# Scores and transposed scores in pairs of slots, probabilities times V in threes, and the banks divided anew

### What does this kernel compute?

```python
h = _L0_tok_ref(turns, poly_coeffs, pos_table, ln_gamma, ln_beta, x)   # gather, polynomial, layernorm
h = h + _L0_attn_ref(_layernorm(h, axis=-1), ...)
h = h + _L0_ffn_ref(_layernorm(h, axis=-1), ...)                       # 4 experts, top 1
...
        # attention: x is 64 x 128 x 192, H = 12 heads, HD = 16
        q1, k1, v1 = _qkv(x, W_qkv1)
        q2, k2, v2 = _qkv(x, W_qkv2)
        attn1 = jax.nn.softmax(jnp.einsum('bhnd,bhmd->bhnm', q1, k1) * scale, axis=-1)
        attn2 = jax.nn.softmax(jnp.einsum('bhnd,bhmd->bhnm', q2, k2) * scale, axis=-1)
        lam = (lambda_1 - lambda_2 + LAMBDA_INIT)[None, :, None, None]
        diff_attn = attn1 - lam * attn2
        out = jnp.einsum('bhnm,bhmd->bhnd', diff_attn, v1)
        out = out.transpose(0, 2, 1, 3).reshape(B, N, C)
        ...
        out = (o32 * rms * norm_w).astype(out.dtype)
        return out @ W_proj + b_proj
```

### What does the change do?

TensorE walks the slots two at a time. It issues the scores of two chunks, interleaved into the two score banks, then the transposed scores of two chunks into two transposed banks (one before), each pair after one wait for the older pair's readers. The products of probabilities and V are issued for three chunks in a row, four times in a step (`PV_PLAN`, `weighted`). The second transposed bank is taken from `misc`, which has three banks now; the small results RK and GL lie beside those of F2 and KP in one bank, so E1 waits for RK and h1 for GL as well. There are six probability buffers in place of four, the transposed scores come one slot later, and the tasks of all engines are placed anew (the ACT, DVE and POOL plans are left out below, as is the move of `m0` and `m1` behind the maxima in a VectorE slot, and the new names of the banks at their readers).

```diff
-TBANKS, OBANKS = 1, 1
-LAG_S, LAG_T, LAG_PV = 6, 17, 19
-
-
-
-PE_PLAN = {"F5b": (0, 1), "F1": (0, 3), "NM0": (1, -1), "F6a": (1, 1), "RK": (1, -5), "F6b": (2, 1), "KO1": (2, -2),
-           "KT": (3, -3), "F2": (3, 3), "KO2": (5, -2), "KG": (5, -4), "KPa": (5, -3), "Va": (6, 1),
-           "KPb": (6, -3), "F3": (7, 2), "NM1": (8, -1), "Vb": (8, 1), "KO3": (9, -2), "GL": (9, -4), "F4a": (9, 2),
-           "F4b": (10, 2), "KO0": (10, -1), "F5a": (11, 2)}
...
+PROBS = 6
+PV_PLAN = {0: (10, -1), 1: (0, -2), 2: (4, -2), 3: (6, -2)}
+PE_PLAN = {"F1": (0, 3), "KO0": (1, -2), "NM0": (1, -1), "F2": (2, 3), "RK": (2, -5), "F6a": (2, 1), "F6b": (3, 1),
+           "KO1": (3, -2), "KT": (4, -3), "KG": (5, -4), "Va": (5, 1), "Vb": (5, 1), "KO2": (6, -2), "NM1": (7, -1),
+           "F3": (7, 2), "KO3": (8, -2), "KPa": (8, -3), "KPb": (8, -3), "GL": (9, -4), "F4a": (9, 2), "F4b": (9, 2),
+           "F5a": (10, 2), "F5b": (11, 2)}
...
-MISC = 4
-BANK_OF = {"F1": 1, "NM0": 3, "NM1": 3, "F6": 0, "RK": 1, "KT": 2, "KO1": 3, "F2": 1, "KO2": 2, "KG": 0, "KP": 3, "V": 1,
-           "F3": 0, "KO3": 2, "GL": 3, "F4": 0, "F5": 2, "KO0": 3}
+MISC = 3
+BANK_OF = {"F1": 1, "KO0": 2, "NM0": 0, "F2": 1, "RK": 1, "F6": 2, "KO1": 0, "KT": 1, "KG": 2, "V": 0, "KO2": 1, "NM1": 0,
+           "F3": 2, "KO3": 0, "KP": 2, "GL": 2, "F4": 1, "F5": 0}
+
+BESIDE = {"RK": "F2", "GL": "KP"}
+ASIDE = GB * D
...
-        t_bank = [bank(f"t_bank{c}") for c in range(TBANKS)]
-        o_bank = [bank(f"o_bank{c}") for c in range(OBANKS)]
+        t_bank = [bank(f"t_bank{c}") for c in range(2)]
+        o_bank = bank("o_bank")
         misc = [bank(f"misc{c}") for c in range(MISC)]
 
-        u_bank, y_bank = s_bank + t_bank + misc[2:3], o_bank + misc[3:4]
+        u_bank, y_bank = s_bank + t_bank, [o_bank, misc[2]]
...
+                base = base_name(name)
+                if name.endswith("b"):
+                    return misc[BANK_OF[base]]
+                partner = BESIDE.get(base)
+                if partner and at.active(PE_PLAN[partner if partner in PE_PLAN else partner + "a"][1]):
+                    return misc[BANK_OF[base]][:, ASIDE:]
                 n = PE_TASKS.index(name)
-                if name.endswith("b"):
-                    return misc[BANK_OF[base_name(name)]]
                 order = [(at, t) for t in PE_TASKS[:n]][::-1] + [(at.before(), t) for t in PE_TASKS[::-1]]
...
                 for at_, t in order:
-                    if BANK_OF[base_name(t)] == BANK_OF[base_name(name)] and at_.active(PE_PLAN[t][1]):
-                        sem_name, per, nth = READ_BY[base_name(t)]
+                    last_ = base_name(t)
+                    if BANK_OF[last_] == BANK_OF[base] and at_.active(PE_PLAN[t][1]):
+                        sem_name, per, nth = READ_BY[last_]
                         ge(pe, S[sem_name], at_.val(PE_PLAN[t][1], per, nth))
-                        break
-                return misc[BANK_OF[base_name(name)]]
+                        if last_ not in BESIDE:
+                            break
+                return misc[BANK_OF[base]] if not partner else misc[BANK_OF[base]][:, ASIDE:]
...
-                    pe.wait_ge(S["setup_dve"], 1)
-                for slot in range(SLOTS):
+                for slot in range(0, SLOTS, 2):
                     off, k = chunk_of(slot, LAG_S)
-                    off_t, k_t = chunk_of(slot, LAG_T)
-                    scores, turned = at.active(off), at.active(off_t)
-                    if scores:
+                    if at.active(off):
                         if k == 0:
                             ge(pe, ops_in[at.par(off)], at.turned(off, 12 * 16))
-                        ge(pe, S["s_used"], at.val(off, NCH, k - 1))
-                    if turned:
-                        if k_t % CH == 0:
-                            ge(pe, nm_in[k_t // CH][at.par(off_t)], at.turned(off_t, 32))
-                        ge(pe, S["p_ready"], at.val(off_t, NCH, k_t + 1 - TBANKS))
-                    for i in range(4):
-
-                        if scores:
-                            rows, p, n = head_of(k, i, HD * 3)
-                            mm = pe.matmul(s_bank[k % 2][:, i * P:i * P + P], Qs[at.par(off)][rows, p, n],
-                                           Ks[at.par(off)][rows, p, n], start=True, stop=True)
-                            if i == 3:
-                                mm.then_inc(S["s_ready"], 1)
-                        if turned:
-                            rows, p, n = head_of(k_t, i, HD * 3 + 1)
-                            mm = pe.matmul(t_bank[k_t % TBANKS][:, i * P:i * P + P], Ks[at.par(off_t)][rows, p, n],
-                                           Qs[at.par(off_t)][rows, p, n], start=True, stop=True)
-                            if i == 3:
-                                mm.then_inc(S["t_ready"], 1)
-                    off, k = chunk_of(slot, LAG_PV)
+                        ge(pe, S["s_used"], at.val(off, NCH, k))
+                        for i in range(4):
+                            for a in range(2):
+
+                                rows, p, n = head_of(k + a, i, HD * 3)
+                                mm = pe.matmul(s_bank[a][:, i * P:i * P + P], Qs[at.par(off)][rows, p, n],
+                                               Ks[at.par(off)][rows, p, n], start=True, stop=True)
+                                if i == 3:
+                                    mm.then_inc(S["s_ready"], 1)
+                    off, k = chunk_of(slot, LAG_T)
                     if at.active(off):
-
-                        c, b, cc = at.par(off), k // CH, k % CH
-                        w = k // 3
-                        if k == 0:
-                            ge(pe, S["v_set"], at.val(off, 1, 1))
-                        if cc == 3:
-                            ge(pe, S["vl_set"], at.val(off, GB, b + 1))
-                        if k % 3 == 0:
-                            ge(pe, S["o_set"], at.val(off, 4, w + 1 - OBANKS))
-                        ge(pe, S["p_ready"], at.val(off, NCH, k + 1))
-                        for j in range(4):
-                            head = (4 * cc + j) % HEADS
-                            mm = pe.matmul(o_bank[w % OBANKS][32 * j:32 * j + HD + 1, (cc % 3) * P:(cc % 3) * P + P],
-                                           (Vx if w % 2 == 0 else Vl)[c][:, b, head, :], probs[k % 4][:, j * P:j * P + P],
-                                           start=True, stop=True)
-                        mm.then_inc(S["pv_done"], 1)
+                        if k % CH == 0:
+                            ge(pe, nm_in[k // CH][at.par(off)], at.turned(off, 32))
+                        ge(pe, S["p_ready"], at.val(off, NCH, k))
+                        for i in range(4):
+                            for a in range(2):
+
+                                rows, p, n = head_of(k + a, i, HD * 3 + 1)
+                                mm = pe.matmul(t_bank[a][:, i * P:i * P + P], Ks[at.par(off)][rows, p, n],
+                                               Qs[at.par(off)][rows, p, n], start=True, stop=True)
+                                if i == 3:
+                                    mm.then_inc(S["t_ready"], 1)
+                    for w in range(4):
+                        if PV_PLAN[w][0] == slot and at.active(PV_PLAN[w][1]):
+                            weighted(at, w, PV_PLAN[w][1])
                     for name in PE_TASKS:
-                        if PE_PLAN[name][0] == slot:
+                        if slot <= PE_PLAN[name][0] < slot + 2:
                             task(at, name)
...
+            def weighted(at, w, off):
+
+                c, b = at.par(off), w // 2
+                if w == 0:
+                    if at.const + off == 0:
+                        pe.wait_ge(S["setup_dve"], 1)
+                    ge(pe, S["v_set"], at.val(off, 1, 1))
+                if w % 2 == 1:
+                    ge(pe, S["vl_set"], at.val(off, GB, b + 1))
+                ge(pe, S["o_set"], at.val(off, 4, w))
+                for k in range(3 * w, 3 * w + 3):
+                    ge(pe, S["p_ready"], at.val(off, NCH, k + 1))
+                    for j in range(4):
+                        head = (4 * (k % CH) + j) % HEADS
+                        mm = pe.matmul(o_bank[32 * j:32 * j + HD + 1, (k % 3) * P:(k % 3) * P + P],
+                                       (Vx if w % 2 == 0 else Vl)[c][:, b, head, :], probs[k % PROBS][:, j * P:j * P + P],
+                                       start=True, stop=True)
+                    mm.then_inc(S["pv_done"], 1)
...
-                        ge(act, S["pv_done"], at.val(off, NCH, k - 3))
-                        nc.scalar.activation(probs[k % 4][:, :], t_bank[k % TBANKS][:, :], ACT.Exp, scale=SCALE)\
+                        ge(act, S["pv_done"], at.val(off, NCH, k + 1 - PROBS))
+                        nc.scalar.activation(probs[k % PROBS][:, :], t_bank[k % 2][:, :], ACT.Exp, scale=SCALE)\
```

(53 more changed lines are left out.)

### What does the profiler show before the change?

How to read it: one execution, slowest core, us unless ns; L and a number is a source line. 1 busy time by engine, 2 the same in 40 slices (tenths; PEclk the granted TensorE clock), 3 DMA queues, 4 the chain that set the end, 5 groups by cost and what they waited for, 6 DMA issues and landing times.

```text
span 1039.5 us, 35428 instructions
## 1 busy us (share of the span) xinstructions
PE 887.2 (85%) x11866; PEld 616.5 (59%) x11867; DVE 769.2 (74%) x2202; ACT 652.1 (63%) x1409; POOL 593.3 (57%) x1054
## 2 busy tenths in 40 slices
PE   0669899999999889999999989877619999999995
PEld 0445566666655556555656556544308788887784
DVE  2557789899989888988898898874475666666663
ACT  0326788778877778787778777764625445444441
POOL 5564678788777777777877785422431223223322
PEclk9957999999999999999999999985558999999998
DMA  3274655756666657666666756537142222222220
GB/s 80 58 96 101 110 102 120 139 111 111 136 114 118 115 118 120 116 117 132 110 115 123 136 111 102 130 75 212 55 140 76 75 92 92 79 86 93 83 82 9
DMA packets 157317, 108.85 MB, mean 105 GB/s; under 512 B 17652, under 2 KB 146790, under 8 KB 157174
## 3 DMA queue, kind: packets, MB, share of 16 engines
q1 hardware_dynamic: 141554, 79.94, 39.9%
q0 software_dynamic: 9504, 19.68, 6.1%
q10 hardware_dynamic: 6116, 7.36, 2.5%
HBM read 59.91 MB, written 47.20 MB: 103 GB/s over the span
## 4 chain that ended last, share of the span: by engine, by line
PE 59%; DVE 21%; issue 10%; DMA 3%; POOL 3%; ACT 2%; SPq 1%; ACTq 0%; DVEq 0%; POOLq 0%
PE s_bank L770 7%; PE o_bank L794 7%; PE misc L707 6%; PE s_bank L832 6%; DVE nm L1136 6%; PE misc L671 5%; PE o_bank L844 5%; PE misc L844 5%; PE misc L663 4%; PE misc L723 4%; DVE bst L1105 3%; PE t_bank L832 3%; PE misc L832 3%; DVE qkl L1266 2%; PE misc L693 2%
## 5 line engine op out<-in xcount | busy, mean ns | idle before, releaser
L914 ACT ACTIVATE probs<-t_bank 128x512 f32<-128x512 f32 x384 | 228.0, 594 | 123.4 <-PE t_bank L776 115.4
L1136 DVE TENSOR_REDUCE nm<-s_bank 128x4 f16<-128x512 f32 x384 | 260.4, 678 | 44.1 <-PE s_bank L770 33.0
L770 PE MATMUL s_bank<-Ks_all,Qs_all 48*128 48x128 f16 x1536 | 153.9, 222 | 43.0 <-DVE nm L1136 20.2
L625 POOL DMA_INDIRECT out_dram<-xn,tokens x70 | 72.8, 1040 | 188.8 <-DVE xn L1385 177.5
L776 PE MATMUL t_bank<-Qs_all,Ks_all 49*128 49x128 f16 x1536 | 165.0, 225 | 3.8 <-DMA Qs_all<-nmT 3.4
L707 PE MATMUL misc<-xT,wqkv 128*128 128x256 f16 x960 | 146.3, 288 | 14.9 <-DVE qkl L1266 11.7
L770 PEld LDWEIGHTS s_bank<-Ks_all,Qs_all 48*128 48x128 f16 x1536 | 92.6, 96 | 111.9 <-issue 56.4
L707 PEld LDWEIGHTS misc<-xT,wqkv 128*128 128x128 f16 x960 | 83.2, 102 | 59.1 <-issue 26.9
L776 PEld LDWEIGHTS t_bank<-Qs_all,Ks_all 49*128 49x128 f16 x1536 | 92.3, 96 | 7.2 <-DMA Qs_all<-nmT 3.8
L855 ACT ACTIVATE xT<-misc 128x768 f16<-128x768 f16 x50 | 40.6, 811 | 89.0 <-PE misc L663 62.5
L575 POOL DMA_INDIRECT turn<-in_L_tok_turns_dram,idx x64 | 65.2, 1019 | 34.8 <-POOL idx L570 25.1
(11 more groups left out here) (180 smaller groups left out, 2001.8 us busy)
## 6 DMA issues: line engine op xcount, KB each, us to landing
Qs_all<-qk_dram SPq DMA_DIRECT2D x192, 96.0 KB
Ks_all<-qk_dram SPq DMA_DIRECT2D x192, 96.0 KB
row<-routed SPq DMA_DIRECT2D x35, 400.0 KB, 3.1
qk_dram<-qkh SPq DMA_DIRECT2D x32, 256.0 KB
qk_dram<-qkl SPq DMA_DIRECT2D x32, 256.0 KB
qk_dram<-qkh SPq DMA_DIRECT2D x32, 128.0 KB, 1.9
qk_dram<-qkl SPq DMA_DIRECT2D x32, 128.0 KB, 2.7
hb<-in_L_ffn_W_dram ACTq DMA_DIRECT2D x1, 2304.0 KB, 22.1
```

Of the source, the lines that this page charges most:

```text
L770: mm = pe.matmul(s_bank[k % 2][:, i * P:i * P + P], Qs[at.par(off)][rows, p, n], Ks[at.par(off)][rows, p, n], start=True, stop=True)
L914: nc.scalar.activation(probs[k % 4][:, :], t_bank[k % TBANKS][:, :], ACT.Exp, scale=SCALE)\
L1136: V.tensor_reduce(nm[at.par(off)][:, b, k % 2, 4 * (cc // 2):4 * (cc // 2) + 4], s_bank[k % 2][:, :].rearrange("n (i m) -> n i m", i=4), A ...
```

### What were the times without the change?

| | before |
|---|---|
| time, median of 3 | 1042.95 us |
| profiled execution | 1041.22 us, span 1039.5 us |
| PE matmul busy | 887.2 us (85%) |
| DVE busy | 769.2 us (74%) |
| ACT busy | 652.1 us (63%) |
| POOL busy | 593.3 us (57%) |
| first stage in full flow, by the slices | about 100 to 700 us |
| second stage | about 760 to 1035 us |

### What was expected?

The prediction took TensorE to bound the first stage, with VectorE close behind. Of 45 us in saved turns most would not arrive: steps 0.6 us shorter save 19 us over 32 steps, giving 1024 us, range 998 to 1050.

### Faster or slower?

Run time went up by 4.2%.

The kernel takes 1087.61 us after the change (median of 4 runs, 1083.90 to 1088.49) against 1042.59 us before (median of 4): a ratio of 1.0425, with an interval from 1.0395 to 1.0456. That is 45.0 us lost. The forecast was 1024 us, with a range that ended at 1050.

A forecast was written before the change was run, and what follows sets the result against it.

The forecast's parts named there:

- the turns: First stage, TensorE: switches between kinds of matmul, about 0.10 us each; fewer of them saves 1.4 us of TensorE a step.
- the step of 19.6 us: First stage: the step expected after the change, 0.6 us shorter than 20.2, so 32 steps save 19 us.
- the sum: First stage: busy time in a step after the change, 16.8 us on TensorE against an unchanged 17.4 on VectorE.
- the way to the other side: First stage: strongest case for a slowdown, pair wait plus banks handed on later, 1056 us; slower had chance 0.24.
- the pair wait: First stage: both score banks read before refilling empties VectorE's queue six times a step, about 0.3 us each, 1.8 us.
- the banks as such: First stage: three misc banks hold more claims back, and banks handed on later cost some more; no separate size given.

### Why was the prediction wrong?

**The main cause** is the order of work on POOL, which the prediction did not look at. Along with one bank fewer for small results, the change placed the routing tasks one slot later: VectorE casts the numbers of the rows that a group's tokens go to (its slots) in slot 5 of the step, and POOL scatters by them in slot 5, still ahead of its part of xs, the normalized input of a younger group. POOL takes its work in order, so in the step looked at it stood idle for 2.54 us in front of the scatter, scattered for 2.4 us, and only then did xs, whose input had been complete for 3.7 us. TensorE's transposes of xs (F3) wait for it, ScalarE's copy xT waits for them, the projections F4 wait for xT and the output projection KP for the bank that xT empties, VectorE waits for these and for the scores behind them, and its slots of the next group come after. This ring sets a step of 22.1 us at the full clock, against 20.0 before. With the later cast and scatter put alone into the kernel before it took 1080.70 us against 1042.33, that is 38.4 us more, where the whole change costs 45.0. With the scatter alone moved behind xs in the changed kernel it took 1064.85 us in place of 1087.61, which gives back 22.8 of the 45.0. So the ring is shown from both sides, but the two sizes differ: taking it out leaves half of the loss.

The Trainium skill (PSUM — Partial Sum Buffer, Engine vs sequencer instructions) says that the queues of ScalarE, VectorE and GpSimdE are strict FIFO. The trace agrees: xs began 0.02 us after the second scatter ended, 3.71 us after its input.

**Right: the turns.** The prediction put a turn from one kind of matmul to the next at 0.10 us and the saving at 1.4 us in a step, 45 us over 32 steps. By the starts in the trace after, six pairs of blocks save 0.09 us each and four threes 0.27 each, 1.6 us in a step, and TensorE's busy time fell by 51.2 us (887.2 to 836.0). The Trainium skill (TensorEngine Tiling (Array Packing), Key Properties) says that a change of the tiling mode drains TensorE; the 0.64 us of two blocks that fell to 0.55, and the 1.05 of three that fell to 0.78, fit that, but no run here separates the drain from another cost of the turn.

**Wrong: the step of 19.6 us.** This is the step of the sum that failed. The prediction had 16.8 us of TensorE and 17.4 of VectorE busy in a step, and expected 19.6 us, 0.6 less than before and 2.2 above the larger sum, without saying which waits these 2.2 us are. It measured 22.2 us at the full clock. The kernel's step is not set by either sum but by rings of waits through four engines in fixed order, and the change rewrote that order. With the products in threes alone, TensorE was busy 14 us less in 300, and the kernel took about 1% longer (0.5 to 1.4): a saving on TensorE need not shorten the step. And POOL, busy for only 209.6 us in 300 before, has no term in the sum, while its order of work cost most.

**Small: the way to the other side.** The prediction named the pair wait, VectorE's queue running empty because both score banks must be read first, and put 1056 us to it, 13 more than before. The wait did grow, from 11.1 to 27.4 us of TensorE in 300. But with the slots walked one at a time it vanished, and the kernel still took 1076.91 and 1089.05 us. While the ring held the step, TensorE had to wait somewhere. With the scatter behind xs the pairs did have a price: 1064.85 us with them and 1059.14 without, four runs each that don't overlap. So this way exists, with about 6 us here, and doesn't explain 45.

**Not the banks as such.** The prediction said that three banks hold more claims back. They do, TensorE's KP waits 11.7 us in 300 for the bank of F3. But with four such banks in place of three, and one transposed bank in place of two, both with the slots walked one at a time, the kernel was no faster with the early scatter (1094.34 us, against 1076.91 and 1089.05), and had the ratio 1.0139 against 1.0142 with the late one. That leaves room for about 1% either way. That the lack of a bank forced the later plan is a likely reading of the diff and was not tested.

**What stays open.** With the scatter behind xs 2.1% are left (1.3 to 2.9). The products in threes cost about 1% by themselves in the kernel before, and the pairs about 0.6% in the kernel with the late scatter, which together would be most of it. But the two sizes of the ring, 38.4 and 22.8 us, show that effects here don't add, and threes were not undone in the changed kernel. Moving KP and GL to another bank as well took the time back to 1087.10 us, at a lower granted clock, and why is not known.

### What carries over to other kernels?

In a pipeline whose engines each run a fixed plan, follow the chain of waits once around and list what every engine on it does just ahead of the link, above all on the engine that looks idle; a task placed ahead of a link must have its input ready by then. When a change moves tasks between slots, cost these moves first and the saved instructions second. And test a suspected wait by removing it: without TensorE's longest wait (its scores for the maxima, 27.4 us in 300) the kernel kept most of its loss, while one entry of POOL's plan was worth 2.1%.

### What was not expected of the hardware?

The granted clock of TensorE differed between kernels that do the same matmuls: its mean over the run was 0.93 before and 0.92 after in the profiled executions, and 0.886 to 0.902 in the four runs of the kernel with the late scatter and KP and GL in another bank (1087.10 us). Within that kernel it was 1.00, that is 2.4 GHz, in 150 to 200 us and 0.80, between the levels of 1.2 and 2.4 GHz, in 500 to 550 us, and TensorE had 610 matmuls in the second stretch against 700 in the first with more busy time, 42.3 us against 39.1. Whether the lower clock made this kernel slow or its waits lowered the clock is not shown, so stretches at the same granted clock are the ones to compare.
